# Vision tower with experts: the next pair's choosing, normalized and scaled rows at other steps of the cycle

**Profiler page.** The page is one execution under the profiler, slowest core; times in us unless marked ns, Lnnn a source line. Parts: engine busy times, 40 slices in busy tenths (PEclk is TensorE's granted clock), DMA queues, the critical chain, the costliest instruction groups (busy, mean ns, idle before and its releaser), DMA issues. The chain is left out here.

```text
span 3363.9 us, 48285 instructions
## 1 busy us (share of the span) xinstructions
PE 2968.3 (88%) x16735; PEld 1262.8 (38%) x16735; DVE 2377.3 (71%) x4419; ACT 1798.1 (53%) x2758; POOL 1002.0 (30%) x1115
## 2 busy tenths in 40 slices
PE   6884479999999999999999599999999999999998
PEld 2331234444444444444444233333333333333333
DVE  3896368888888887888887266666666666666666
ACT  4661225555566555556555355555555555555554
POOL 0000353545544444544441122222222222222221
PEclk8997579999989898989898699999999999999999
DMA  4313243333333334333331100000000000000000
GB/s 121 92 61 90 63 98 76 70 76 73 74 76 79 82 82 82 68 75 74 63 57 29 39 10 26 26 26 26 26 26 26 26 23 26 20 26 26 26 26 13
DMA packets 76640, 176.76 MB, mean 53 GB/s; under 512 B 22736, under 2 KB 22736, under 8 KB 76272
## 3 DMA queue, kind: packets, MB, share of 16 engines
q1 hardware_dynamic: 75824, 171.19, 21.8%
q10 hardware_dynamic: 576, 2.49, 0.3%
HBM read 93.50 MB, written 71.21 MB: 49 GB/s over the span
## 5 line engine op out<-in xcount | busy, mean ns | idle before, releaser
L1165 ACT ACTIVATE a_probs<-psum 128x516 f32<-128x516 f32 (+5 forms) x1152 | 656.8, 598 | 467.5 <-PE psum L1470 456.1
L1770 ACT ACTIVATE e_gate<-psum,unscale 128x512 f32<-128x512 f32 (+2 forms) x712 | 485.7, 685 | 605.3 <-PE psum L2012 595.4
L2012 PE MATMUL psum<-e_halves,w 128*128 128x512 f16 (+2 forms) x2846 | 729.7, 382 | 18.7 <-ACT e_gate L1770 18.7
L1905 DVE SCALAR_TENSOR_TENSOR e_hidden<-psum,unscale,e_gate 128x512 f32<-128x512 f32 (+2 forms) x711 | 528.2, 745 | 262.8 <-PE psum L2012 196.3
L1323 DVE TENSOR_REDUCE a_maxima<-psum 128x1 f32<-128x512 f32 (+2 forms) x704 | 462.6, 684 | 149.4 <-PE psum L1453 72.3
L1453 PE MATMUL psum<-a_split 96*128 96x512 bf16 (+3 forms) x1536 | 519.1, 363 | 54.2 <-DVE a_maxima L1323 42.3
L1470 PE MATMUL psum<-a_split 99*128 99x258 bf16 (+5 forms) x2304 | 466.8, 288 | 33.6 <-ACT a_probs L1165 26.9
L2012 PEld LDWEIGHTS psum<-e_halves,w 128*128 128x128 f16 (+2 forms) x2846 | 288.2, 107 | 501.5 <-issue 218.0
L2022 PE MATMUL psum<-e_hidden,late 128*64 128x512 f32 (+1 forms) x1048 | 345.3, 630 | 63.2 <-DVE e_hidden L1905 62.7
L1058 POOL TENSOR_SCALAR_AFFINE_SELECT a_probs<-a_probs 128x256 f32<-128x256 f32 x512 | 204.1, 412 | 564.9 <-ACT a_probs L1165 561.7
L1491 PE MATMUL psum<-a_probs,a_values 128*32 128x258 f32 (+4 forms) x4608 | 337.9, 407 | 0.0
(11 more groups left out here) (238 smaller groups left out, 3665.2 us busy)
## 6 DMA issues: line engine op xcount, KB each, us to landing
a_split<-scratch_parts SPq DMA_DIRECT2D x192, 128.2 KB, 4.6
scratch_parts<-a_parts SPq DMA_DIRECT2D x16, 769.5 KB, 3.9
a_split<-scratch_parts SPq DMA_DIRECT2D x192, 64.1 KB, 4.9
e_x<-scratch_x SPq DMA_DIRECT2D x17, 513.0 KB, 4.4
e_h<-scratch_h SPq DMA_DIRECT2D x17, 513.0 KB, 5.2
scratch_h<-h SPq DMA_DIRECT2D x16, 513.0 KB, 4.7
scratch_mixed<-o SPq DMA_DIRECT2D x16, 513.0 KB, 4.8
a_pair_h<-scratch_h SPq DMA_DIRECT2D x16, 513.0 KB, 3.6
```

The lines of the kernel that those rows point to most:

```text
L1165: act.activation(pr[(2 * at + half) % RING][0:keys, :, 0:n], psum[0:keys, b:b + 2, 0:n], ACT.Exp, scale=HD ** -0.5).then_inc(exps, 1)
L1770: act.activation(gate[y % GATE_RING][0:held, :], bank[A_BANKS[y % 2]][0:held, :], ACT.Silu, scale=chip.unscale[0:held, 0:1]).then_inc(gate ...
L1905: dve.scalar_tensor_tensor(hidden[i][0:held, :], bank[B_BANKS[y % 2]][0:held, :], chip.unscale[0:held, 1:2], gate[y % GATE_RING][0:held, : ...
L2012: ins = pe.matmul(to[0:held, :], weights[:, at:at + held], cut(halves[slot][b], c), start=part == 0, stop=part == 1)
```

**Timings so far.**

| | before |
|---|---|
| time, median of 3 (range) | 3369.76 us (3367.78 to 3370.98) |
| profiled execution: time / span | 3365.66 us / 3363.9 us |
| granted TensorE clock, mean | 0.918 |
| TensorE (PE) busy | 2968.3 us (88%) |
| VectorE (DVE) busy | 2377.3 us (71%) |
| ScalarE (ACT) busy | 1798.1 us (53%) |
| GpSimd (POOL) busy | 1002.0 us (30%) |
| `hide` L1905: count, mean of one | 711, 745 ns |

**Task.**

```python
flat = _rmsnorm(x, ln2_w).reshape(-1, Cx)
probs = jax.nn.softmax(flat @ router_w.T, axis=-1)
tp, ti = jax.lax.top_k(probs, TOPK)                       # TOPK = 2
tp = tp / (jnp.sum(tp, axis=-1, keepdims=True) + 1e-09)
weights = jnp.sum(tp[..., None] * jax.nn.one_hot(ti, NE, dtype=flat.dtype), axis=1)
for e in range(NE):                                       # NE = 8, hidden width 170
    hh = jax.nn.silu(flat @ w1[e].T) * (flat @ w3[e].T)
    out = out + weights[:, e:e + 1] * (hh @ w2[e].T)
return x + out.reshape(Bx, Tx, Cx)
```

**Patch.** Parts of the choosing, of the normalized rows and of the scaled ones get other steps; no operation is added or dropped. The table shows the unit of each step in its block (the step modulo 11); weighings are at units 2, 5, 7 and 10.

| entry | step before (unit) | step after (unit) |
|---|---|---|
| flat | 18 (7) | 19 (8) |
| split 0, 1 | 19 (8), 20 (9) | 20 (9), 22 (0) |
| route | 22 (0) | 23 (1) |
| choose 0 | 23 (1) | 24 (2) |
| exponents | 27 (5) | 25 (3) |
| choose 1 to 12 | 29 to 40, one a step | 26, 28, 30, 31, 33, 34, 36, 37, 39, 39, 41, 42 |
| turn_weights | 42 (9) | 43 (10) |

```diff
+CHOOSE_AT = (24, 26, 28, 30, 31, 33, 34, 36, 37, 39, 39, 41, 42)
...
-    ahead = {10: ("square", 0), 12: ("mean", 0), 13: ("mean", 1), 16: ("norm", 0), 18: ("flat", 0), 19: ("split", 0),
-             20: ("split", 1), 22: ("route", 0), 23: ("choose", 0), 27: ("exponents", 0), 42: ("turn_weights", 0)}
-    ahead.update({28 + x: ("choose", x) for x in range(1, CHOICES)})
+    ahead = {10: ("square", 0), 12: ("mean", 0), 13: ("mean", 1), 16: ("norm", 0), 19: ("flat", 0), 20: ("split", 0),
+             22: ("split", 1), 23: ("route", 0), 25: ("exponents", 0), 43: ("turn_weights", 0)}
     order = []
     for x in range(AHEAD_STEPS, Y + AHEAD_STEPS):
         order += step_events(x)
         if x in ahead:
             order.append(ahead[x])
+        order += [("choose", n) for n, at in enumerate(CHOOSE_AT) if at == x]
     return order
```

**Forecast.** TensorE was taken to set the pace of the experts. Waits removed, 5.1 us a cycle, less 2.4 us added left 2.7 us net, times 16 cycles 43 us: 3327 us, range 3306 to 3350 us.

**After the run.** Change in run time: -2.2%.

The changed kernel takes 3292.6 us (median of 4 runs, 3292.16 to 3295.1) against 3368.77 us (4 runs, 3360.0 to 3370.98): ratio 0.978, 95% interval 0.9762 to 0.9798, so by the ratio 74 us or 2.2% faster. The profiled executions have spans of 3293.4 and 3363.9 us.

The account below looks back on a forecast made before the run.

Parts of the forecast that it names:

- Four late hidden blocks: TensorE's four waits a cycle, 0.97 us each, for a hidden block VectorE made late; 3.9 us a cycle forecast to go.
- the route's wait: TensorE's stand before the route product for the spread's copy just ahead; 0.7 us a cycle forecast to go.
- two small ones: Two small TensorE waits in the experts' cycle, not further specified; 0.5 us a cycle forecast to go.
- bank: New wait: the next spread needs the bank that part 0, now after step 24's weighing, frees 0.6 us later.
- behind the Exp: New wait: the Exp with two table loads, 2.9 us of ScalarE, ahead of two gates step 28 needs; about 0.6 us.
- turned weights: New wait: the turned weights have one step less before they are spread; 0.3 us a cycle.
- normalized and scaled rows: New wait: without the route between, these rows may hold `hide` at steps 21 to 23; about 0.9 us a cycle.
- The strongest way to slower: Exp stops TensorE nearly 2.9 us, bank and turned weights 1.5 more, scaled rows 1.3: 5.7 against 5.1 removed, 3379 us.
- 43 us as the sum: Whole kernel: 2.7 us net a cycle times 16 cycles, giving 3327 us; faster by over 0.2% given 0.93.

**Why the prediction was right in direction and too small.**

The forecast was 43 us faster; the measured gain is 74 us (3292.6 against 3368.77 us, 0.978). Its main cause is that TensorE waits less. The kernel before lost 5.1 us a cycle to late hidden blocks and to the route's product, the changed one loses about 1.75 us at new places; the cycle at full clock went from 86.74 to 83.52 us, 3.22 us in each of 16 cycles or 51 us. The second cause, some 20 us, is TensorE's clock. That the place beside GpSimd's additions makes such a wait is shown: with one part of the choosing alone put back behind a weighing, its second operation took 1.27 us and not 0.29 us, TensorE stood 0.99 us again, and the kernel was 18 us slower. The Trainium skill, SBUF — State Buffer, section "SBUF: two separate sides", says that VectorE and GpSimd share a pair of ports as an exclusive lock, taken, beside a GpSimd operation that reads SBUF, by a VectorE operation with two SBUF inputs, and that the later one blocks fully; the trace agrees, as the 0.29 us operation started 0.15 us into the 1.27 us addition and ended only 0.15 us behind its end.

The forecast went point by point as follows.

- *Four late hidden blocks (3.9 us), the route's wait (0.7) and two small ones (0.5) go.* Right: in the changed trace they are gone, but for one of 0.39 us, counted among the new ones. Moving the normalized and scaled rows, the route and the first part of the choosing alone shortened the cycle by 1.09 us, moving the rest alone by 2.11 us, 3.20 us together.
- *New waits: bank 0.6, behind the Exp 0.6, turned weights 0.3, normalized and scaled rows 0.9 us, 2.4 together.* Three were sized well: 0.45, 0.66 and 0.25 us. The rows term was too large: 0.39 us at step 21 was all. The new waits add up to 1.75 us, and the cycle is 3.2 us shorter where 2.7 were forecast; that is 8 us in 16 cycles.
- *The strongest way to slower, a stand of TensorE through the whole 2.9 us of the Exp with its table loads,* did not come: 0.66 us of it reached TensorE.
- *43 us as the sum, 3327 us, at the least 3306 us.* Here the forecast failed; 3292.6 us lies below its range. The sum priced waits alone and held TensorE's clock for full and steady, which put a term at nothing without a reason: the clock. In 12 of 15 cycles of the kernel before, the granted clock fell to 0.50 (1.2 GHz) for a few microseconds just behind the router's narrow products, which made the cycle 88.4 us instead of 86.74 us; the changed kernel has no such drop. That is 20 us in the 15 cycles, the larger part of the 31 us that were missing.

With the route alone moved by one step (and with it the first part of the choosing, which follows it), the drop was gone from all 15 cycles and the kernel 21 us faster, though the waits changed by only 0.19 us a cycle. So the route's move brought this part of the gain. With the route left at its old step and either the choosing or the normalized and scaled rows moved, the drop stayed in 6 and in 5 of 15 cycles; in the first of these the waits ahead of the route were what they had been, so fewer waits there are not what made it rarer, and what sets the count stays open. What TensorE did before the fall: it stood 0.69 us for the spread's copy, then made products of 16 columns, after waits of 1.14 and 1.09 us some 8 and 5 us earlier. These two waits by themselves are not enough: with both kept and the route moved, the clock stayed at 1.00. Whether the 0.69 us or the place of the narrow products decides stays open. The Trainium skill, TensorE: Matmul & The Clock Gate, Part 1, says that the gate follows how busy TensorE has recently been and runs on its own time, so that the same program can meet it differently from run to run; the trace shows the like from cycle to cycle, as of 15 cycles with the same steps and waits 12 had the drop and 3 had not.

What could have been seen ahead: in the profile page's row of slices the clock of the experts reads 9, which is 0.9 or more, but over long stretches the granted clock before is 0.98. And 1,280 us divided by the 14.6 cycles that the forecast counted is 87.7 us, where a cycle without a drop takes 86.7 to 86.9 us.

**What to carry to other kernels.**

Small work of a side engine should follow the operation that the busiest engine waits for next, and should not stand right behind the one that starts another engine's work on the same port. Elsewhere it may be stretched too, if nobody waits behind it: one that took 0.28 us before takes 0.66 us in the changed kernel, and TensorE does not wait. Where a cycle repeats, measure several of them, and add the granted clock over the whole stage to the waits: 0.98 is 2% that no row of waits shows, and a product with few columns behind a wait is a place to look for it.

**What the runs showed of the hardware.**

- The clock fell for about 3.4 us (0.70, 0.50 and 0.95 in three stretches of 2 us) and cost some 1.64 us, though TensorE's longest wait in the 12 us before was 1.14 us. It fell after the waits had ended, just behind the narrow products. The same steps gave the drop in 12 of 15 cycles; with other entries moved and the route left, it came in 6 and in 5.
- Which engine is stretched goes by which starts first, and the sum does not shrink: the changed kernel's VectorE is no less busy (2382.4 against 2377.3 us). Three operations fell from about 1.2 us to 0.29 and 0.23 us, while others rose: one from 0.48 to 0.99 us, three from 0.28 to 0.66 us, and flat from 1.22 to 1.86 us. Flat started 0.16 us ahead of GpSimd's addition before, and the addition took 2.18 us; now it starts 0.50 us behind it, and the addition takes 1.27 us. All but flat's was hidden: TensorE's 0.39 us at step 21 are for the hidden block that VectorE makes right behind flat.
- A reciprocal of 16 columns kept its 0.25 us in the middle of a GpSimd addition of 1.27 us, while a copy of 128 columns to bf16, with one SBUF input as well, took 1.26 us there and 0.23 us elsewhere.
